# Five places for y and a normalisation three tiles ahead in the experts' loops of a gated attention block

## What was changed

`y` gets five places, one for each tile of a pass, so that its place is the tile's place in the pass. ScalarE normalises tile s+3 in step s in place of tile s+2, still behind the high part of tile s+1, and waits before it for the transpose of the tile five earlier.

```diff
+    AHEAD = 3
...
-        y = rows_of(0, TURNS)
-        biased = rows_of(TURNS, TURNS)
-        result = rows_of(2 * TURNS, R)
-        first = 2 * (2 * TURNS + R) * D
+        y = rows_of(0, R)
+        biased = rows_of(R, TURNS)
+        result = rows_of(R + TURNS, R)
+        first = 2 * (2 * R + TURNS) * D
...
-                    last = pe.transpose(c.yT_bank[s][:, t, :], y[:, s, t * P:(t + 1) * P], ident[:])
+                    last = pe.transpose(c.yT_bank[buffer(s)][:, t, :], y[:, s, t * P:(t + 1) * P], ident[:])
...
-                        transpose_y(c, R * r + s + 1, buffer(s + 1))
+                        transpose_y(c, R * r + s + 1, (s + 1) % R)
...
                 act.wait_ge(c.got[s], 16 * r + 16)
-                if later(j, 2):
-                    act.wait_ge(c.yT_summed, j - 1)
+                if later(j, R):
+
+                    act.wait_ge(c.yT_summed, j - R + 1)
...
-                act.activation(y[:, buffer(s), :], c.x_got[:, s, :], ACT.Identity, bias=own[:, 0:1],
+                act.activation(y[:, s, :], c.x_got[:, s, :], ACT.Identity, bias=own[:, 0:1],
...
-                    if live(2):
-                        normalize(c, *at(r, s, 2))
+                    if live(AHEAD):
+                        normalize(c, *at(r, s, AHEAD))
...
-                tiles = run(act, c, step, 2)
+                tiles = run(act, c, step, AHEAD)
```

## The computation

```python
x = x + tanh(g_xattn[0]) * _L0_xattn_ref(_layernorm(x), ctx_1024, ...)
x = x + tanh(g_ffn[0]) * _L0_ffn_ref(_layernorm(x), ...)

def _L0_ffn_ref(inputs, gate_w, gate_b, expert_w, expert_b):
    ...
    weights, selected = jax.lax.top_k(gate_probs, 2)
    ...
    expert_out = einsum('td,edh->teh', x, expert_w) + expert_b
    out = einsum('te,teh->th', combine_w, expert_out)
```

## Where the time went without the edit

| what | value |
|---|---|
| time, median of 3 runs | 1458.95 us (1457.74 to 1460.48) |
| profiled execution, its own time | 1460.45 us |
| its span | 1458.7 us |
| mean granted TensorE clock | 0.954 |
| TensorE, VectorE, ScalarE, GpSimd busy | 90%, 78%, 55%, 48% |
| normalisations from 1060 us on, first and second loop | 45 and 70 |
| TensorE idle before the transposes from 1060 us on | 21.4 us, 18.4 of it until L1820 |
| ScalarE idle before L1820 until a gather landed, first and second loop | 19.8 us and 69.2 us |
| starts of three transposes in a row in the first loop | 1153.23, 1156.26, 1159.29 us |
| TensorE clock and DMA share, 1100 to 1150 us | 1.00, 0.48 |
| TensorE clock and DMA share, 1200 to 1250 us | 0.93, 0.50 |
| TensorE clock and DMA share, 1300 to 1350 us | 1.00, 0.73 |

### Profiler output for the unedited kernel

The page is one execution under the profiler, slowest core; times in us unless marked ns, Lnnn a source line. Parts: engine busy times, 40 slices in busy tenths (PEclk is TensorE's granted clock), DMA queues, the critical chain, the costliest instruction groups (busy, mean ns, idle before and its releaser), DMA issues. The chain is left out here.

```text
span 1458.7 us, 31240 instructions
## 1 busy us (share of the span) xinstructions
PE 1310.9 (90%) x7181; PEld 674.5 (46%) x7182; DVE 1140.0 (78%) x2891; ACT 798.9 (55%) x2843; POOL 697.4 (48%) x651
## 2 busy tenths in 40 slices
PE   5576799999999999999999999992399998899997
PEld 4432255555555555555555555541155544444443
DVE  5866788899999999999999999985266665666665
ACT  5765666666665666666566666652244433344432
POOL 0360123244544554455455445436266655566664
PEclk9787899999999999999999999996599999999999
DMA  5895578899897797987898977873344434677773
GB/s 204 213 254 168 174 158 196 191 213 236 232 210 183 177 241 191 251 202 188 190 239 215 233 186 181 183 166 117 127 161 162 156 123 148 203 235 227 231 227 105
DMA packets 415499, 280.70 MB, mean 192 GB/s; under 512 B 319965, under 2 KB 348701, under 8 KB 415054
## 3 DMA queue, kind: packets, MB, share of 16 engines
q1 hardware_dynamic: 387598, 205.85, 57.8%
q0 software_dynamic: 27840, 74.18, 16.1%
HBM read 123.62 MB, written 83.07 MB: 142 GB/s over the span
## 5 line engine op out<-in xcount | busy, mean ns | idle before, releaser
L850 PE MATMUL scores<-m_sb,zT 128*128 (+2 forms) x2304 | 415.4, 339 | 8.3 <-PEq L156 8.3
L949 ACT ACTIVATE expd<-scores,less 128x77 f32<-128x77 f32 x1024 | 317.9, 329 | 184.7 <-DVE less L1045 183.8
L865 PE MATMUL mix<-u_sb,pT 128*128 128x512 f16 x1728 | 383.5, 379 | 0.9 <-DVE x_out L1070 0.9
L1789 PE MATMUL out_bank<-w_parts,m_sb 128*128 x1440 | 337.7, 385 | 0.7
L850 PEld LDWEIGHTS scores<-m_sb,zT 128*128 128x128 f16 x2304 | 220.8, 98 | 175.6 <-issue 11.6
L865 PEld LDWEIGHTS mix<-u_sb,pT 128*128 128x128 f16 x1728 | 169.0, 98 | 198.0 <-DVE x_out L1070 1.1
L949 ACT ACTIVATION_READ_ACCUMULATOR expd<-scores,less 128x1 f32 x1024 | 213.5, 208 | 0.0
L1789 PEld LDWEIGHTS out_bank<-w_parts,m_sb 128*128 128x128 f16 x1440 | 142.9, 99 | 150.8 <-issue 12.4
L1482 POOL DMA_INDIRECT table<-payload,row_i x128 | 159.7, 1247 | 54.2 <-issue 33.4
L1396 POOL TENSOR_TENSOR z_parts<-z,z_parts 128x512 f16<-128x512 f32 x62 | 71.7, 1157 | 192.5 <-ACT z_parts L940 192.5
L1861 DVE SCALAR_TENSOR_TENSOR m_sb<-out_bank,expert_bias 128x512 f32<-128x512 f32 x120 | 82.8, 690 | 100.4 <-PE out_bank L1789 100.0
(11 more groups left out here) (171 smaller groups left out, 1740.7 us busy)
## 6 DMA issues: line engine op xcount, KB each, us to landing
comb<-x_out SPq DMA_DIRECT2D x64, 512.0 KB, 3.3
x_ln<-in_x_dram SPq DMA_DIRECT2D x64, 256.0 KB
x_res<-in_x_dram SPq DMA_DIRECT2D x64, 256.0 KB, 2.8
w_raw<-in_L_ffn_expert_w_dram SPq DMA_DIRECT2D x64, 128.0 KB, 2.4
m_dram<-m_stage SPq DMA_DIRECT2D x32, 231.0 KB, 5.6
u_dram<-m_sb SPq DMA_DIRECT2D x48, 154.0 KB
m_sb<-m_dram SPq DMA_DIRECT2D x12, 616.0 KB, 4.5
u_sb<-u_dram SPq DMA_DIRECT2D x6, 1024.0 KB, 6.4
```

Of the source, the lines that this page charges most:

```text
L850: last = pe.matmul(scores[s][k][:, 0:n], zT[:, s, zp, t, :], m, start=(t == 0 and (zp, mp) == PRODUCTS[0]), stop=(t == DT - 1 and (zp, mp) ...
L865: last = pe.matmul(mix[:], pT[:, s, pp, k, :], u_sb[:, k, up, :], start=(k == 0 and (pp, up) == PRODUCTS[0]), stop=False)
L949: last = act.activation(expd[:, s, h * KEYS:(h + 1) * KEYS], scores[s][k][:, at:at + KEYS], ACT.Exp, bias=less[:, s, h:h + 1], scale=1.0 / ...
L1789: last = pe.matmul(c.out_bank[s][:], yT[:, s, yp, t, :], w_parts[:, bass.ds(e, 1), t, wp, :].rearrange("p a n -> p (a n)"), start=(t == 0 ...
```

## Expected

The prediction took a ring through gather, ScalarE and VectorE, spanning three tiles after the change, to bound the experts' loops. 11 us in the first loop and 19 in the second sum to 30 us, giving 1489 us, between 1471 and 1504.

## On the chip

Run time went up by 1.3%.

The changed kernel takes 1479.46 us (median of 9 runs; the kernel before 1459.38 us beside it, 10 runs). The ratio is 1.013, 95% interval 1.0115 to 1.0144: 1.3% slower, some 20 us. The profiled execution took 1481.01 us, its span is 1479.3 us, at a mean granted TensorE clock of 0.954, as before. One of the nine runs took 2792.82 us, and the ratio and its interval leave it out.

A forecast was written before the change was run, and what follows sets the result against it.

The forecast's parts named there:

- The mechanism: Experts' loops: ScalarE's wait for a gather moves one tile ahead, delaying the high part from 1327.04 to about 1329.0.
- the term of the first loop: First experts' loop: a three-tile cycle of 9.8 us, 3.26 us a tile against 3.03, over some 48 tiles 11 us slower.
- the term of the second: Second experts' loop: 3.49 us a tile against 3.22, over 70 tiles 19 us slower.
- The ring: Second loop: finish, scatter, gather, normalisation, high and low part close a chain over three tiles, 10.5 us, 3.49 a tile.
- The low part in front of the finish: VectorE, experts' loops: low part runs ahead of the previous product's finish, so finish, next scatter and gather slip; no size given.
- The way to the other side: Both loops: gathers mostly land before ScalarE asks, TensorE's 18.4 us wait goes, about 1441 us; faster by over 0.2%: 0.06.
- gaps on TensorE might cost clock: Experts' loops: idle gaps on TensorE may lower its clock; no size or chance given.
- longer steps might relieve the transfers: Experts' loops: longer steps may relieve transfers and shorten the 4.43 us from gather to normalisation; no chance given.

## Looking back

### Why the prediction was right, and which term of it was too large

The prediction was 1489 us, 30 us more than before: 11 us for the first of the two loops over the experts' tiles and 19 for the second. Measured were 1479.46 us, 20 more. The mechanism was right; the term of the first loop was three times too large, and the term of the second came out close in part by luck.

**The cause.** The kernel becomes slower because ScalarE works in program order. For each tile it does two things: it normalises the rows that a gather brought, and later it takes the high half-precision part of their transpose, from which VectorE makes the low part and TensorE the products. With the normalisation three tiles ahead, ScalarE's wait for the gather of tile s+3 stands in front of the high part of tile s+2, which has nothing to do with that gather. In the steady second loop (46 tiles) ScalarE's waits for gathers grew from 47.2 to 103.2 us, VectorE began to wait 55.0 us for the high part, and the pace fell from 3.238 to 3.495 us a tile. The prediction named this mechanism. With five places for `y` but the normalisation left two tiles ahead the kernel took 1462.48 us against 1461.38 (ratio 1.0007, 0.9995 to 1.002), so it is the order and not the places. A kernel that kept the normalisation two tiles ahead, but made ScalarE wait one tile earlier for the gather, took 1471.11 us against 1461.38: the wait alone costs time. How the 20 us divide between that wait and the normalisation behind it is not shown.

In the trace a wait on ScalarE held what stood behind it, whatever its tile: the high part started 0.72 us behind the start of a normalisation that had waited 2.17 us for another tile's gather. The Trainium skill, "Trainium Architecture — The Big Picture", section "Inside one NeuronCore", says that each engine has an instruction stream of its own and that the engines synchronise only through semaphores. The trace agrees: the waits of 103.2 us on ScalarE end with a gather, and the 55.0 us on VectorE with a step of ScalarE.

**The ring.** A gather has to wait for the result of the tile five before it, so the steps of a tile close a ring. The prediction said that before the change TensorE didn't set the pace of the second loop, and that after it a ring of finish (VectorE adds bias and sum), scatter, gather, landing, normalisation, high part and low part would turn once in 10.5 us for three tiles, 3.49 us each. One turn in the trace after has 3.81 + 4.78 + 0.72 + 0.60 + 0.61 = 10.52 us between two finishes that are three tiles apart, and 3.495 us a tile over 46 tiles. This is shown, not only argued: with the gather begun ahead of the scatter, which shortens one link of the ring by 1.2 us, the changed kernel ran at 3.147 us a tile and took 1455.0 us. The same edit in the kernel before gave 1447.44 us against 1461.38, where the pace stopped at TensorE's own 3.07.

**The low part in front of the finish.** The prediction said that VectorE would run the late low part ahead of the finish of the product before, so that the finish slips too. In the timeline after, the low part starts at 1347.50 and the finish right behind it at 1348.11, and VectorE's idle time ahead of the finish, waiting for the products, is 1.6 us over 46 tiles, against 36.4 before. So the finish comes with the low part of the next tile and not with its own products, and the ring covers three tiles and not four.

**The term that was too large.** The prediction put 11 us on the first loop (3.26 against 3.03 us a tile over 48 tiles) and it lost 3.4. Both paces were off. The 3.03 was read from three transposes in a row; the mean before is 3.079, because at the end of each pass two of five steps take 3.1 to 3.2 us. And the ring was put at 9.8 us: for normalisation, high part, low part and handovers it added 0.81 + 0.59 + 0.68 + 0.15 = 2.23 us from full durations, where the first loop after the change has 0.72 + 0.61 + 0.72 = 2.05 us from start to start, on average. One turn there:

```profile
1153.17 0.69 DVE L1863 SCALAR_TENSOR_TENSOR m_sb<-out_bank,expert_bias 128x512 f32<-128x512 f32 x1
...
1156.99 1.03 POOL L1724 DMA_INDIRECT one_ring<-comb,token  x1 [0.30 <-issue]
...
1160.73 0.81 ACT L1822 ACTIVATE m_sb<-one_ring,slots 128x512 f32<-128x512 f32 x1 [1.74 <-DMA one_ring<-comb,token]
...
1161.45 0.57 ACT L1813 CAST m_sb<-yT_bank 128x512 f16<-128x512 f32 x1
...
1162.05 0.69 DVE L1859 TENSOR_TENSOR m_sb<-yT_bank,m_sb 128x512 f16<-128x512 f32 x1 [0.78 <-ACT m_sb L1813]
...
1162.83 0.69 DVE L1863 SCALAR_TENSOR_TENSOR m_sb<-out_bank,expert_bias 128x512 f32<-128x512 f32 x1
```

This turn is 3.82 + 3.74 + 0.72 + 0.60 + 0.78 = 9.66 us. From tile 10 to tile 44 the mean turn is 9.5 us, 3.174 a tile. The measured difference of 0.095 us a tile is less than half of the predicted 0.23. In the second loop the same error, 0.27 us there, was made up by another. The 4.43 us from the start of a gather to its normalisation was one row, and the shortest of the steady second loop before the change, where the median was 4.75 us; after the change mean and median were 4.70, 0.27 more than the row. That the ring came out at 10.5 us is so in part luck.

**The second loop's term.** 19 us was predicted and about 17.5 measured (3.5 at the start, 11.8 in the steady part, 2.2 at the end). With three tiles ahead in the first loop alone the kernel lost 2.8 us, so the second loop's loss is its own. But only the 11.8 us are shown to be the ring's. In the start and the end single tiles had slow products, at a lower granted clock. The twelve matmuls of a tile take 2.75 us; at the start (tiles 50 to 62) two tiles took 3.68 and 4.44 us before and 5.20 and 4.45 us after, at the end (tiles 108 to 119) none was slow before and one took 4.29 us after. That makes 1.5 of the 3.5 us and 1.5 of the 2.2. A slow set near the end also stands in the traces of the kernel with the five places alone (4.44 us) and of that with three tiles ahead in the first loop only (4.42 us), whose steady second loop is no slower or hardly so (3.255 and 3.209 us a tile), so it is not shown that the change brings it.

**The way to the other side.** The prediction said that if gathers had mostly landed when asked for, TensorE's wait for normalised tiles, 18.4 us from 1060 us on, would go, and the time would be about 1441 us. It fell to 12.4 us, and in the steady second loop from 3.6 to 0.4 us, so that gain came; but ScalarE waited for the gather of nearly every tile (64 of 70 in the second loop, against 58 before), and TensorE's wait returned in front of the products, 13.6 us in the steady second loop against 0.0.

**What else could be thought.** The prediction left open that gaps on TensorE might cost clock. In the steady second loop they did not: the granted clock was 1.00 before and after. In the start of that loop it was 0.91 before (1205 to 1265 us) and 0.89 after (1208 to 1271 us), and in its end 0.96 (from 1413.7 us) and 0.93 (from 1432.1 us); the slow products told above lie there. The prediction also left open that longer steps might relieve the transfers. The DMA share of the steady loop fell from 0.72 to 0.67, and the landings hardly shortened (medians 4.75 and 4.70 us).

### What to carry to other kernels

Before work is moved earlier on an engine that runs in order, ask what its wait will stand in front of: it should stand behind all work that doesn't need it. In a ring of buffers count how many tiles one turn of the ring spans, for a step taken earlier on one engine can take a tile out of that count; here 12.8 us over four tiles became 10.5 us over three. And the link to shorten may be a matter of order elsewhere: beginning the gather ahead of the scatter took 14 us off the kernel before.

### What the runs showed of the hardware

- TensorE's busy share hides a ring. The kernel before had it busy 144.62 of 149 us in the steady second loop, 97%, at 3.238 us a tile, and yet the gather begun ahead of the scatter brought 3.071. The Trainium skill, "Perfetto Trace Analysis", section "Identifying the Most-Contended Engine", says that the matmul busy share "is not a good measure of how close you are to roofline". The traces agree: at 97% busy, the same products could still be done 5% faster.
- An instruction on ScalarE starts before the record of the one ahead of it ends: the high part began 0.72 us behind the start of an 0.81 us normalisation, and a normalisation 0.48 us behind the start of a 0.58 us high part. Adding up full durations and a handover made the predicted ring 0.2 to 0.3 us too long.
- In the kernel before, from the start of a gather to the normalisation that waits for it took 3.73 us on average in the first loop, where a gather brings 128 rows of 512 numbers (3.5 to 3.9 us over 29 gathers, at a DMA share of 0.47), and 4.8 us in the second, where the rows have 1024 numbers (4.4 to 5.5 us over 45 gathers, at a share of 0.72), though GpSimd's record of it ends after 1.03 us in both cases. How much of the difference is the size and how much the load was not tried.
- The same twelve matmuls took 2.75 us in most places and 3.7 to 5.2 us in a few, all where the granted clock was below 1.00 (0.52 from 1231 to 1237 us in the changed kernel, where a set took 5.20 us). Such a set followed gaps on TensorE: 4.44 us behind 2.02 us idle at 1257.17 us in the kernel before, 4.29 us behind 1.77 and 0.83 us in the changed one. Yet behind 2.26 us idle the kernel before kept its 2.75 us at 1420.02.
